# Gated conv and scan block on one core: VectorE takes the gate product ahead of the step's second pair of scans

## What was changed

In VectorE's step the gate product is issued ahead of `pair_scans(s, 1)`; before, it came right behind it. Both orders have the same instructions and the same waits; the `stats` call and `pair_adds(s, 1)` stay behind both.

```diff
                     if scan:
                         pair_adds(s, 0)
-                        pair_scans(s, 1)
                     if gate:
                         gate_values(gg)
+                    if scan:
+                        pair_scans(s, 1)
                     if x and not (final_x and s >= PER_UNIT - 2):
                         stats(gx + 2, e, pair_of(x_job, n, s, e) + 1)
                     if scan:
```

## The program it belongs to

```python
# x: (8, 96, 96, 256) float32; D = 256
h = (x - mean(x)) * rsqrt(var(x) + 1e-5) * ln_g + ln_b
x_in, gate = split(h @ w_in + b_in, 2, axis=-1)
gate = sigmoid(gate)
u = silu(depthwise_conv3x3(x_in, conv_w) + conv_b)
# _ssm_scan: a first-order recurrence along the 9216 positions of an image, per channel
def bid(s):
    yf = _ssm_scan(s, a_logit, ssm_b, ssm_c, ssm_d)
    yb = flip(_ssm_scan(flip(s), a_logit, ssm_b, ssm_c, ssm_d))
    return 0.5 * (yf + yb)
y = 0.5 * (bid(u in row order) + bid(u in column order)) * gate
out = x + y @ w_out + b_out
```

## Where the time went without the edit

| | kernel before |
|---|---|
| median of 3 (lowest, highest) | 3358.69 us (3356.7, 3365.62) |
| profiled execution: time, span | 3362.3 us, 3360.5 us |
| mean granted TensorE clock | 0.956 |
| busy: PE, DVE, ACT, POOL | 2842.3 (85%), 2860.5 (85%), 1891.8 (56%), 1297.8 (39%) us |
| mean DMA rate over the span | 228 GB/s |

### One profiled run, no edit

The page is one execution under the profiler, slowest core; times in us unless marked ns, Lnnn a source line. Parts: engine busy times, 40 slices in busy tenths (PEclk is TensorE's granted clock), DMA queues, the critical chain, the costliest instruction groups (busy, mean ns, idle before and its releaser), DMA issues.

```text
span 3360.5 us, 55668 instructions
## 1 busy us (share of the span) xinstructions
PE 2842.3 (85%) x17480; PEld 1574.3 (47%) x17480; DVE 2860.5 (85%) x3224; ACT 1891.8 (56%) x3138; POOL 1297.8 (39%) x1157
## 2 busy tenths in 40 slices
PE   4688667799999999899989999899999988885589
PEld 2343233445545555454445554454554544443366
DVE  4515999899998989889888999899898999899923
ACT  4667353657566575657556575656657553534255
POOL 3313566454443736335353645535362610000000
PEclk8899888999999999999999999999999999898899
DMA  6778787888888797878878787878888797874441
GB/s 223 268 183 197 184 236 183 243 243 268 242 248 262 221 284 228 243 237 256 257 216 273 224 272 237 242 241 256 262 230 281 226 274 205 244 198 146 147 153 67
DMA packets 567749, 764.60 MB, mean 228 GB/s; under 512 B 42049, under 2 KB 503361, under 8 KB 567489
## 3 DMA queue, kind: packets, MB, share of 16 engines
q1 hardware_dynamic: 500288, 695.55, 71.8%
q10 hardware_dynamic: 67200, 66.07, 5.6%
HBM read 521.62 MB, written 239.86 MB: 227 GB/s over the span
## 4 chain that ended last, share of the span: by engine, by line
issue 38%; POOL 27%; DVE 13%; PE 9%; DMA 7%; ACT 3%; SPq 2%; ACTq 0%; POOLq 0%; DVEq 0%
POOL ln_x L823 8%; POOL lt L818 6%; POOL ln_x L825 5%; DMA xg<-in_x_dram 5%; DVE slot L1015 4%; POOL lt L819 4%; PE ps_o L568 3%; PE ps_x L535 2%; POOL ln_gt L833 2%; DVE u_col L976 2%; POOL ln_ring L828 1%; PE ps_g L535 1%; DMA out_dram<-xo 1%; DVE u_col L995 1%; DVE hs L995 1%
## 5 line engine op out<-in xcount | busy, mean ns | idle before, releaser
L556 PE MATMUL ps_c<-cb,wc 128*32 128x380 f32 (+1 forms) x9216 | 844.0, 503 | 15.4 <-DMA cb<-xin_scratch 15.1
L818 POOL TENSOR_SCALAR lt<-mv 128x3 f32<-128x3 f32 x192 | 278.2, 1449 | 1359.9 <-DVE mv L958 1305.5
L535 PE MATMUL ps_x<-xt_x,w_in_sb 128*128 128x384 f32 x1536 | 567.4, 514 | 56.9 <-ACT xt_x L707 56.9
L568 PE MATMUL ps_o<-w_out_sb,sg 128*128 128x256 f32 x2016 | 545.2, 404 | 0.0
L535 PE MATMUL ps_g<-xt_g,w_in_sb 128*128 128x384 f32 x1440 | 511.7, 498 | 17.5 <-ACT xt_g L700 16.1
L556 PEld LDWEIGHTS ps_c<-cb,wc 128*32 128x32 f32 x9216 | 269.7, 112 | 469.7 <-issue 449.8
L655 ACT ACTIVATE xn_g<-xg,ln_gt 128x256 f32<-128x256 f32 x507 | 267.7, 593 | 390.2 <-DMA xg<-in_x_dram 387.3
L535 PEld LDWEIGHTS ps_x<-xt_x,w_in_sb 128*128 128x128 f32 x1536 | 285.1, 195 | 328.3 <-issue 120.2
L568 PEld LDWEIGHTS ps_o<-w_out_sb,sg 128*128 128x128 f32 x2016 | 372.2, 206 | 86.8 <-issue 19.5
L655 ACT ACTIVATE xa<-xa,ln_x 128x256 f32<-128x256 f32 x540 | 285.0, 599 | 205.7 <-POOL ln_ring L828 205.6
L535 PEld LDWEIGHTS ps_g<-xt_g,w_in_sb 128*128 128x128 f32 x1440 | 259.9, 190 | 262.4 <-issue 94.6
(11 more groups left out here) (107 smaller groups left out, 4038.4 us busy)
## 6 DMA issues: line engine op xcount, KB each, us to landing
tab<-ratio_scratch SPq DMA_DIRECT2D x386, 384.0 KB, 5.6
cb<-xin_scratch SPq DMA_DIRECT2D x768, 192.0 KB, 4.5
xin_scratch<-xs SPq DMA_DIRECT2D x192, 384.0 KB, 3.4
xa<-in_x_dram SPq DMA_DIRECT2D x182, 384.0 KB, 5.6
xg<-in_x_dram SPq DMA_DIRECT2D x181, 384.0 KB, 6.6
scan_scratch<-slot SPq DMA_DIRECT2D x84, 768.0 KB, 8.1
sg<-scan_scratch SPq DMA_DIRECT2D x168, 384.0 KB, 5.0
out_dram<-xo ACTq DMA_DIRECT2D x168, 384.0 KB, 6.4
```

What stands on the lines that cost most here:

```text
L535: ins = pe.matmul(ps_t[:, j, 0:JOB], w_in_sb[:, k, first + j * P:first + (j + 1) * P], src[:, k, :], start=(k == 0), stop=(k == KH - 1))
L556: ins = pe.matmul(acc[b][WIDE * g:WIDE * (g + 1), :, lo:hi], wc[:, j, g, dw + 1, b, :], cb[e][:, g, :, lo + dw:hi + dw], start=(dw == 0), ...
L568: ins = pe.matmul(o, parts[k][:, t * P:(t + 1) * P], w_out_sb[:, k, :], start=False, stop=(k == KH - 1))
L818: pool.tensor_scalar(lt[:, 0, :], mv[:, :, 1], 1.0, LN_EPS, ALU.mult, ALU.add).then_inc(ln_step, 1)
```

## Timing with the edit

New time over old: 1.0201, so slower.

| | before | after |
|---|---|---|
| median (lowest, highest) | 3361.43 us (3356.7, 3365.62), 4 runs | 3427.55 us (3427.05, 3433.09), 4 runs |
| ratio to before | | 1.0201 (95% interval 1.0182 to 1.0220) |
| span of the profiled execution | 3360.5 us | 3425.4 us |
| VectorE busy, and idle in the span | 2860.5, 500.0 us | 2855.3, 570.1 us |
| idle of VectorE just before the gate product | 110.2 us | 192.7 us |

A forecast was written before the change was run, and what follows sets the result against it. The prediction took VectorE, the fullest engine, to bound the steady stretch. 50 us from row-order steps and 10 us from column-order steps summed to 60 us slower: 3418 us, range 3350 to 3490.

The forecast's parts named there:

- The engine that bounds: VectorE is fullest and loses no work; only less waiting can pay. TensorE's savings, from 172.9 us of waits, lie mostly in column-order steps.
- The case against: TensorE sets more steps; an earlier output projection pulls the loads ahead: about 3320 us (faster by over 0.3%: 0.17).
- Row-order steps, 50 us: Gate product comes too early for its input; growth about 0.6 us in some 84 row steps: 50 us.
- The loop over two steps: Row-order chain from residual through xg, xs and sg to the residual after next: 32.2 us, at most 16.1 a step.
- The load of sg as the late input: In row-order steps sg lands 4.87 us after issue; VectorE would wait 5.5 us before the gate product, not 1.96.
- Column-order steps, 10 us: Longer adds bring VectorE to the gate product about when sg lands: 0 to 0.3 us, some 10 us in 84 steps.

## Review

### Why the prediction was right, and where its steps were not

**The main cause.** The gate product moved 3.6 us ahead in VectorE's order, to a place where in the row-order steps its inputs are not there yet. VectorE then stands still with two scans behind it that could run: its idle time in front of the gate product rose from 110.2 to 192.7 us, its work stayed the same (2860.5 and 2855.3 us busy), 12.5 us came back in its wait for another load, that of xa, and the span rose by 64.9 us, from 3360.5 to 3425.4. With the new order in the column-order steps alone, 1.1% was lost; the first of them, which waits, grew from 13.97 to 16.75 us, while the five after it, which find both inputs, kept their length within 0.2 us. A wait is what costs, not the order. The ten kernels that were profiled bear it out: their spans run from 3315.4 to 3450.1 us, and each span less VectorE's waits in front of the gate product and for the load of xa is between 3115 and 3127 us.

**The engine that bounds.** The prediction said that the change can pay only by less waiting of VectorE, and that what TensorE saves lies mostly in column-order steps, which VectorE bounds. The first held, as the spans of the ten kernels show. TensorE's weight loads waited 172.9 us for the gate product from 1000 to 3000 us before and 176.5 us after; of the 172.9 us, 93 were in column-order steps, so "mostly" was a little over half. In row-order steps the product's start is set by its inputs, and TensorE got it hardly earlier. The case against, TensorE setting more of the steps and a time of 3320 us, did not come about.

**Row-order steps, 50 us.** They took 67 us (4.77 us in each of 14 units; 0.8 us a step where 0.6 was forecast). The direction was right and the term a quarter too small. Its bound held: at most 16.1 us a step was forecast, and the row-order steps took 15.64 us on average, against 14.85 before. But 0.6 us was a choice below that bound and not worked out. With the next term too large, two errors of opposite sign made the sum of 60 us come so near to 66; that is in part luck.

**The loop over two steps.** The prediction had a late gate product push back the residual sum, and with it the load of xg, the norm and what follows, until the inputs two steps on come later too. With the residual sum and the load of xg taken 3.6 us ahead, and the gate product left in its new place, the kernel took 3364.21 us, 1.0010 of before (0.9993 to 1.0027), where the changed kernel took 1.0201. TensorE's work and the DMA traffic are the same in both, so these do not set the inputs' times by themselves. The result is what the loop demands, but it is not proof of it: the same edit in the old order was not run, and if it gained as much there, it would be a second remedy. The loop is made likely, and its share of the 66 us is open.

**The load of sg as the late input.** This step was half wrong. The prediction looked only at the load. Of the 82.5 us of new idle time, 40.0 ended with the load and 42.9 with ScalarE's tanh, which in steps 0 to 2 stands behind a copy of 5.65 us. With the load of sg issued 2 to 5 us earlier against VectorE's coming, behind the second load of the scan table, VectorE waited 10.4 us for it and yet 144.2 us for the tanh, and the new order was still 68 us slower than the old one with the same load (3392.27 and 3324.13 us). In the changed kernel the two inputs arrive within 3 us of each other in each row-order step on average, so that taking one away leaves the other. Both follow the load of xg in the timeline, the tanh over TensorE's gate projection, the load of sg over ScalarE's order (xs behind the norm of xg), the store of xs and SyncE's queue. The term did not suffer much, because it was made from the loop's length and not from the load's own lateness.

**Column-order steps, 10 us.** They took nothing (-4 us). The prediction read one late step, the fifth of the six, in which VectorE would have come 4.6 us after the issue of sg. In the kernel before, the new place stood on average only 2.3 and 2.9 us behind that issue in the second and third column-order steps, where the load took about 5 us to land; by such rows they would have waited. They did not, because the load came to be issued earlier against VectorE: in the changed kernel VectorE came 5.7 and 6.5 us behind the issue. In the second column-order step xs, which the store and the loads behind it wait for, was ready 9.6 us after the residual sum in place of 13.7. That is the pull on the loads that the case against had named, and here it saved waits but no time; no run shows alone what caused it. The prediction also missed that the first column-order step has no adds ahead of the gate product: with the new order in these steps alone VectorE came to the gate product of that step 1.0 us after the issue of sg and waited 4.2 us on average. In the changed kernel it came 3.7 us after the issue and waited 1.6 us: behind row-order steps in the new order, which are longer, SyncE is less late. So the costs of the parts can't be had from the whole's rows, nor simply added.

**What it was not.** Scan table loads that SyncE must hold until the later scans are done, with all that is queued behind them: they come later in column-order steps 7 to 11 too, which kept their length. A cost spread evenly over all steps in this way would give about the measured times of the new order in the column-order steps alone and in steps 0 to 2 alone (1.0106 and 1.0048), so those times do not refute it. The waits speak against it: SyncE waited 840 us for backward scans before, 1558 us in the changed kernel and 1607 us with the residual sum moved ahead, which took the time of before. It can still be a part of the path to sg. TensorE's clock: its mean fell from 0.956 to 0.950 and its busy time rose by 26 us, but a kernel at 0.948 (the new order with the earlier residual and the earlier load of sg) took 3318.56 us, so a lower mean does not by itself go with a longer time here.

The Trainium skill, "Perfetto Trace Analysis", section "Tensor Engine Instruction (MATMUL, LD_WEIGHTS)", says of VectorE, ScalarE and GpSimd that they "are strict FIFO". This trace agrees: in the changed kernel a gate product that waited 3.67 us was followed at once, 0.87 us after its start, by a scan that had needed neither of its inputs.

### What to carry to other kernels

Before moving an instruction ahead on an in-order engine that is the fullest, read for each kind of step, the first of each scan order too, when each of its inputs arrives, against when the engine would come to it; one late input hides another. A wait that grows is worth asking for what it delays in the next round: the instruction that frees the buffer at the head of the input's chain may be the better one to move. In this kernel that move brought the new order back to the time of before (1.0010), though what it would gain in the old order is not known, and an earlier load of one of the two inputs gave back none of the difference between the orders.

### What was not expected of the hardware

The same 384 KB load, that of sg, took a median of 5.0 us from issue to landing in the kernel before, where it was issued behind the four loads of cb, and 3.4 us in the old order when it was issued behind the second table load, there a median of 5.0 us after SyncE's issue before it. A pause ahead of it is not the whole reason: in the new order the same two places gave 5.6 and 3.8 us, and there only 0.7 us lay between the second table load's issue and its own. Issued ahead of the loads of cb, it made the kernel in the old order 1.0% slower (3405.06 us), with VectorE waiting 215.6 us for another load, that of xa, in place of 123.9.
